# Row sum taken from ScalarE's transposed copies, two tiles exchanged, and a second layer with woven sums and dot products

**Trace summary.** The page is one execution under the profiler, slowest core; times in us unless marked ns, Lnnn a source line. Parts: engine busy times, 40 slices in busy tenths (PEclk is TensorE's granted clock), DMA queues, the critical chain, the costliest instruction groups (busy, mean ns, idle before and its releaser), DMA issues.

```text
span 482.3 us, 6256 instructions
## 1 busy us (share of the span) xinstructions
PE 396.7 (82%) x2070; PEld 282.2 (59%) x2070; DVE 369.0 (77%) x731; ACT 246.0 (51%) x511; POOL 255.4 (53%) x268
## 2 busy tenths in 40 slices
PE   7999999996999989999599977899893622987960
PEld 3888888784878868855466644566681311543430
DVE  4999999987999998888999987884451502999900
ACT  4389777848999997634334234444331202432310
POOL 2344331335888666677765388551477773524430
PEclk9599999999999989999979988999997675999995
DMA  8989998410000233357552266421267674633551
GB/s 326 387 291 370 372 344 278 170 47 1 8 6 6 41 91 91 112 159 228 153 151 83 78 206 204 139 86 66 87 191 204 196 208 94 86 46 44 65 67 22
DMA packets 26996, 70.02 MB, mean 145 GB/s; under 512 B 7892, under 2 KB 8148, under 8 KB 24788
## 3 DMA queue, kind: packets, MB, share of 16 engines
q0 software_dynamic: 13056, 38.45, 30.5%
q1 hardware_dynamic: 13904, 31.16, 18.0%
q10 hardware_dynamic: 4, 0.00, 0.0%
HBM read 52.47 MB, written 17.13 MB: 144 GB/s over the span
## 4 chain that ended last, share of the span: by engine, by line
POOL 21%; DVE 20%; issue 14%; another core or an unknown queue 8%; PE 8%; ACT 2%; DMA 1%; DVEq 0%; POOLq 0%; ACTq 0%
POOL s_shared L1271 8%; PE psum L1349 6%; DVE w_seq L1003 4%; POOL out_dram L1284 4%; DVE s_shared L1044 3%; POOL s_shared L1252 3%; POOL s_rs L1282 3%; DVE s_shared L814 3%; DVE s_shared L812 3%; POOL s_x L1290 2%; DVE h_t L1044 2%; DVE s_shared L821 2%; PE psum L1450 1%; DVE s_x L828 1%
## 5 line engine op out<-in xcount | busy, mean ns | idle before, releaser
L1101 ACT ACTIVATE s_shared<-psum,seq_all 128x320 bf16<-128x320 f32 x192 | 81.7, 573 | 6.8 <-PE psum L1349 4.8
L1349 PE MATMUL psum<-s_shared 128*128 128x198 bf16 x768 | 75.0, 253 | 10.4 <-POOL s_shared L1252 10.3
L1349 PEld LDWEIGHTS psum<-s_shared 128*128 128x128 bf16 x768 | 67.8, 97 | 18.2 <-POOL s_shared L1252 10.7
L563 PE MATMUL psum<-w_seq,hT 128*128 128x272 f32 x256 | 63.8, 405 | 0.4 <-ACT w_seq L424 0.4
L1371 PE MATMUL psum<-w_out,hT 128*128 128x512 f32 x128 | 61.6, 626 | 0.0
L563 PEld LDWEIGHTS psum<-w_seq,hT 128*128 128x128 f32 x256 | 49.4, 197 | 10.4 <-ACT w_seq L424 0.5
L1393 PE MATMUL psum<-w_qk,s_early 128*128 128x257 f32 x240 | 54.5, 379 | 0.0
L1319 POOL DMA_INDIRECT out_dram<-s_x,tab x16 | 26.5, 1659 | 43.6 <-ACT s_x L1180 43.3
L1393 PEld LDWEIGHTS psum<-w_qk,s_early 128*128 128x128 f32 x240 | 44.3, 189 | 6.0
L1271 POOL DMA_INDIRECT s_shared<-seq_dram,tab x30 | 37.5, 1248 | 11.3 <-issue 8.9
L1371 PEld LDWEIGHTS psum<-w_out,hT 128*128 128x128 f32 x128 | 26.3, 206 | 26.4 <-issue 25.4
(11 more groups left out here) (267 smaller groups left out, 770.1 us busy)
## 6 DMA issues: line engine op xcount, KB each, us to landing
adj_ring<-in_adj_dram SPq DMA_DIRECT2D x16, 1024.0 KB, 8.1
seq_dram<-seq_all POOLq DMA_DIRECT2D x16, 264.0 KB, 4.4
x_ring<-in_x_dram SPq DMA_DIRECT2D x16, 256.0 KB, 8.6
h_dram<-h_t SPq DMA_DIRECT2D x16, 256.0 KB
w_seq<-in_L_gnn_W_seq_dram SPq DMA_DIRECT2D x1, 1024.0 KB, 5.5
w_q<-in_L_gnn_W_q_dram SPq DMA_DIRECT2D x1, 1024.0 KB, 13.6
w_k<-in_L_gnn_W_k_dram SPq DMA_DIRECT2D x1, 1024.0 KB, 15.8
w_v<-in_L_gnn_W_v_dram SPq DMA_DIRECT2D x1, 1024.0 KB, 9.3
```

What stands on the lines that cost most here:

```text
L563: last = pe.matmul(bank[2 + 2 * (t % 2) + i][:, 0:SX // 2], hT[:, t % 2, c * P:(c + 1) * P], w_seq[:, c, i * (SX // 2):(i + 1) * (SX // 2) ...
L1101: last = act.activation(ind[i][:, j, PAD:], bank[4 + i][:, 0:LN], ACT.Sign, bias=seq_all[:, j, D + n:D + n + 1])
L1349: last = pe.matmul(acc(i)[:, k, 0:3 * W2], ind[i][:, j, k * P:(k + 1) * P], rhs.rearrange("p t w -> p (t w)"), start=(j == 0 and k != 1), ...
```

**Timings so far.**

- median of 3 runs: 483.32 us (482.95 to 484.42)
- the profiled execution, its span: 484.33 us, 482.3 us
- busy share of the span: PE, DVE, ACT, POOL: 82%, 77%, 51%, 53%
- first layer's loop (200 to 345 us): DVE busy in the 20 us from 220, 240, 260, 280, 300, 320: 18.41, 18.65, 18.65, 15.18, 18.02, 11.51 us
- second layer's row fetches, first issue to end of the last: 348.00 to 399.84 us
- DVE busy in the 20 us from 360, 380, 400, 420, 440: 4.05, 5.98, 12.27, 19.05, 18.42 us
- DVE's last instruction ends: 459.40 us
- ScalarE copy from PSUM, 128x512 and 128x256: 0.60 and 0.38 us

**Task.**

```python
h = relu(layernorm(x))
# layer 0: attention over neighbours, 16 heads of 32
seq = (h @ W_seq).reshape(N, H, DH)
scores = leaky_relu(score1[:, :, None] + score2[:, None, :]) + (1 - adj) * -65500
hidden = einsum('hij,jhd->ihd', softmax(scores), seq).reshape(N, 512)
x = x + elu(hidden @ W_out + b_out)
h = relu(layernorm(x))
# layer 1: dot-product attention; a masked or zero score becomes -10000
z = scale * ((h @ W_q.T + b_q) @ (h @ W_k.T + b_k).T) * adj
z = where(z == 0, -10000, z)
x = x + relu(softmax(z) @ (h @ W_v.T + b_v))
```

**Patch.**

- First layer: VectorE's running sum of h goes. ScalarE copies each transpose in four parts of 128 columns instead of one of 512, each with a sum along its columns; tile 4's transpose, not copied before, is copied too. At the end VectorE adds the 16 partial sums and four small matmuls spread the result; the query of one tile stands ahead of them.
- Tiles 5 and 7 change places, and the fetches are dealt out anew.
- Work of VectorE (the product with the weights, or the next scores) goes between the statistics and the wait for GpSimd's inverse root.
- Second layer: adds of a tile alternate with dot products of a later one, the last two tiles with each other; ScalarE writes some bases earlier.

```diff
...
 FULL = 4 + 1
-SEQ = [0, 1, 6, 8, 10, 5, 2, 7, 3, 9, 4, 11, 12, 13, 14, 15]
+SEQ = [0, 1, 6, 8, 10, 7, 2, 5, 3, 9, 4, 11, 12, 13, 14, 15]
 TURN = {t: k for k, t in enumerate(SEQ)}
 AHEAD = {0: 0, 1: 1, 6: 2, 8: 4, 10: 6, 2: 8, 3: 9}
 AHEAD_SLOTS = [(t, s) for t in AHEAD for s in range(SLOTS[t])]
 LATE = {5: 0, 7: 8, 9: 13, 11: 17, 12: 0, 14: 2, 13: 4, 15: 8}
 FREED_BY = {12: 5, 14: 5, 13: 5, 15: 7}
 H1T_FREE = {2: 2, 3: 2, 4: 3, 5: 3, 6: 4, 7: 4, 8: 6, 9: 8}
-GROUPS = [(6, 8, 10), (5,), (7,), (9,), (11,), (12, 14), (13, 15)]
+HEAVY = [k for k in range(T) if SLOTS[SEQ[k]] > 1]
+GROUPS = [(6, 8, 10), (7,), (5,), (9,), (11,), (12, 14), (13, 15)]
 SCORES_AT = {2: 1, 4: 2, 6: 3, 8: 4, 9: 5, 10: 6}
 PLACE = {t: p for p, t in enumerate(t for g in GROUPS for t in g)}
 SCORE = {t: sum(SLOTS[i] for i in PLACE if PLACE[i] < PLACE[t]) for t in PLACE}
-GATHER = {0: ((5, 6, 8), (7, 0, 2)), 1: ((7, 2, 5),), 2: ((9, 0, 3),), 3: ((9, 3, 4), (11, 0, 2)), 4: ((11, 2, 3),),
-          5: ((12, 0, 2),), 6: ((14, 0, 2),), 7: ((13, 0, 3),), 8: ((15, 0, 3),)}
+GATHER = {0: ((5, 0, 3),), 1: ((5, 3, 6),), 2: ((5, 6, 8),), 3: ((9, 0, 3),), 4: ((9, 3, 4), (11, 0, 2)),
+          5: ((11, 2, 3),), 6: ((12, 0, 2), (14, 0, 2)), 7: ((13, 0, 3),), 8: ((15, 0, 3),)}
 X_LATE = {0: (4,), 1: (5,), 2: (6,), 3: (7,), 6: (8, 9), 7: (10, 11), 8: (12, 13), 9: (14,), 10: (15,)}
...
 ROW1 = {t: sum(SLOTS[i] for i in SEQ1[:p]) for p, t in enumerate(SEQ1)}
-EXP1_AT = {2: 1, 4: 2, 8: 3, 11: 4}
-BASES_AT = {0: (1, 2, 3), 1: (4,), 3: (5, 6, 7), 5: (8, 9), 9: (10, 11, 12), 10: (13,), 12: (14, 15)}
-WEIGHTS_AT = {0: 1, 3: 2, 5: 3, 9: 4, 12: 5}
+EXP1_AT = {2: 1, 3: 2, 7: 3, 12: 4}
+BASES_AT = {0: (1, 2, 3, 4), 2: (5, 6), 3: (7,), 5: (8, 9), 8: (10, 11), 9: (12, 13), 13: (14, 15)}
+WEIGHTS_AT = {0: 1, 2: 2, 5: 3, 8: 4, 13: 5}
 STORED = T
...
         assert at <= SHARED
-        h_acc = spare[2]
+        col = spare[2][:, 0:C * T].rearrange("p (c t) -> p c t", c=C)
+        col_sum = spare[2][:, C * T:C * T + C]
         e = [bout_bc[:, :], u_bias_bc[:, 0:D]]
...
 
-                def aggregate(k):
+                def aggregate(k, tile=None):
                     t = SEQ[k]
...
                     w = sc[:, o:o + K, :].unsqueeze(3).to_broadcast([P, K, H, DH])
-                    step(dve.tensor_tensor(rows, rows, w, ALU.mult))
+                    dve.tensor_tensor(rows, rows, w, ALU.mult).then_inc(weighed, 1)
+                    if tile is not None:
+                        norm_bias(tile)
+                    dve.wait_ge(weighed, HEAVY.index(k) + 1)
                     last = dve.tensor_tensor(hb, G(t)[:, 0, 0:D], G(t)[:, 1, 0:D], ALU.add)
...
 
-                def accumulate(t):
-                    dve.wait_ge(h1_done, t + 1)
-                    if t == 0:
-                        dve.tensor_copy(h_acc[:, :], h_t[:, 0, :]).then_inc(summed, 1)
-                    else:
-                        dve.wait_ge(summed, t)
-                        dve.tensor_tensor(h_acc[:, :], h_acc[:, :], h_t[:, t % 2, :], ALU.add).then_inc(summed, 1)
-
                 def lone_totals(b):
...
                 aggregate(3)
-                for k in range(1, T + 2):
-                    if k - 1 < T:
-                        residual(k - 1)
-                    if 0 <= k - 2 < T:
-                        accumulate(k - 2)
+                for k in range(1, T + 1):
+                    residual(k - 1)
                     if k - 1 in SCORES_AT:
                         normalise(SCORES_AT[k - 1])
                     if k <= 2:
                         lone_totals(k - 1)
-                    if k - 1 < T:
+                    behind = k >= 2 and k + 2 in HEAVY and k not in SCORES_AT and k - 1 not in SCORES_AT
+                    if k in SCORES_AT and k - 1 not in SCORES_AT and k > 2:
+                        scores(SCORES_AT[k])
+                        norm_bias(k - 1)
+                    elif not behind:
                         norm_bias(k - 1)
                     if k == 4:
                         lone_rows(0)
                     if k == 6:
                         lone_rows(1)
-                    if k in SCORES_AT:
+                    if k in SCORES_AT and (k - 1 in SCORES_AT or k == 2):
                         scores(SCORES_AT[k])
                     if k >= 2 and k + 2 < T:
-                        aggregate(k + 2)
+                        aggregate(k + 2, k - 1 if behind else None)
                     if k == 6:
                         lone_rows(2)
 
                 dots = [0]
 
-                def dot(t):
+                def dot(t, lo=0, hi=TOP):
                     dve.wait_ge(got[t], 32 * SLOTS[t])
                     dve.wait_ge(u_copied, U_NO[TURN[t]] + 1)
-                    for s in range(SLOTS[t]):
+                    for s in range(lo, min(hi, SLOTS[t])):
                         dots[0] += 1
...
 
+                adds = [0]
+                last_add = {}
+
+                def add_row(t, s):
+                    h = hb[POS1[t] % 4]
+                    if s == 0:
+                        dve.wait_ge(base_ready, POS1[t] + 1)
+                    else:
+                        dve.wait_ge(row_added, last_add[t])
+                    ins = dve.scalar_tensor_tensor(h, row(t, s), z[:, t, s:s + 1], h, ALU.mult, ALU.add)
+                    if s == SLOTS[t] - 1:
+                        ins.then_inc(agg_ready, 1)
+                    else:
+                        adds[0] += 1
+                        last_add[t] = adds[0]
+                        ins.then_inc(row_added, 1)
+
                 def aggregate1(t):
-                    p = POS1[t]
-                    h = hb[p % 4]
-                    dve.wait_ge(base_ready, p + 1)
                     for s in range(SLOTS[t]):
-                        last = dve.scalar_tensor_tensor(h, row(t, s), z[:, t, s:s + 1], h, ALU.mult, ALU.add)
-                        if s < SLOTS[t] - 1:
-                            step(last)
-                        else:
-                            last.then_inc(agg_ready, 1)
+                        add_row(t, s)
+
+                def aggregate_and_dot(t, u, lo=0, hi=TOP):
+                    hi = min(hi, SLOTS[u])
+                    for i in range(max(SLOTS[t], hi - lo)):
+                        if i < SLOTS[t]:
+                            add_row(t, i)
+                        if lo + i < hi:
+                            dot(u, lo + i, lo + i + 1)
 
                 dve.memset(none[:, :], NONE).then_inc(none_set, 1)
                 step(dve.memset(z[:, :, :], 0.0))
+                dve.wait_ge(h1T_done, T)
+                dve.tensor_reduce(col_sum, col, AX_X, ALU.add).then_inc(summed, 1)
                 constants(0, EARLY)
...
                 normalise1(0)
-                for t in range(4):
-                    aggregate1(t)
-                dot(8)
-                dot(10)
+                aggregate1(0)
+                dot(8, 0, 1)
+                aggregate1(1)
+                dot(8, 1, 2)
+                aggregate1(2)
+                dot(10, 0, 1)
+                aggregate1(3)
+                dot(10, 1, 2)
                 scores1(1)
                 constants(EARLY, T)
                 dot(12)
                 normalise1(1)
-                aggregate1(6)
-                dot(14)
+                aggregate_and_dot(6, 14)
                 scores1(2)
-                aggregate1(8)
+                aggregate_and_dot(8, 11)
                 normalise1(2)
-                aggregate1(10)
-                dot(11)
-                dot(13)
-                aggregate1(12)
-                dot(15)
-                dot(9)
-                aggregate1(14)
+                aggregate_and_dot(10, 13)
+                aggregate_and_dot(12, 15)
+                aggregate_and_dot(14, 9)
                 scores1(3)
                 dot(7)
                 normalise1(3)
-                aggregate1(11)
-                dot(5)
-                aggregate1(13)
+                aggregate_and_dot(11, 5, 0, 3)
+                aggregate_and_dot(13, 5, 3, 6)
+                aggregate_and_dot(15, 5, 6, 8)
                 scores1(4)
-                aggregate1(15)
+                aggregate1(9)
                 normalise1(4)
-                aggregate1(9)
-                aggregate1(7)
-                aggregate1(5)
+                for s in range(SLOTS[5]):
+                    if s < SLOTS[7]:
+                        add_row(7, s)
+                    add_row(5, s)
 
...
                         act.wait_ge(u_done, t - EARLY + 1)
-                    act.activation(h1T(t), bank[1], ACT.Copy).then_inc(h1T_done, 1)
+                    for c in range(C):
+                        last = act.activation(h1T(t)[:, c * P:(c + 1) * P], bank[1][:, c * P:(c + 1) * P], ACT.Copy,
+                                              accum_out=col[:, c, t:t + 1])
+                    last.then_inc(h1T_done, 1)
 
...
                         copy_u(U_AT[k])
```

(29 more changed lines are left out.)

**After the run.** Run time went up by 0.78%.

The changed kernel takes 488.48 us (median of 15 runs, 483.64 to 490.96) against 484.42 us (median of 15, 482.95 to 485.26): a ratio of 1.0078, 95% interval 1.0057 to 1.01. It is slower by 0.8%, where 2.6% faster was forecast; less than 2% either way counts as the same here. The ratio is of the fast runs and leaves out the slowest of the 15 as disturbed. Its profiled execution took 487.08 us with a span of 485.5 us, 3.2 us above the span before.

The account below looks back on a forecast made before the run. VectorE was taken to pace the first layer and a dense stretch of the second. Savings of 6.5 + 4 + 2 = 12.5 us off 483.3 gave 470.8 us, likely between 461 and 480.5.

Parts of the forecast that it names:

- VectorE sets the pace: First layer, 220 to 280 us: VectorE busy about 18.6 of every 20 us; dropping its running sum saves 6.5 us.
- Bases written a step earlier: Second layer: earlier ScalarE bases let about 8 us of VectorE work leave 407 to 459 us; half counted, 4 us.
- The gap with no named cause: Second layer: the 21.08 us gap before the base that VectorE's adds at 407.21 us await; it may stay.
- Weaving saves 2 us: Second layer, VectorE: alternating independent adds saves 0.07 us an add, 2 us for 32 adds.
- The tail behind VectorE stays: End of the kernel: what follows VectorE's last work was taken as unchanged, with no saving or cost counted.
- The way to the other side: First layer: four ScalarE copies for one add 10 us in all, the gap stays; about 488 us; slower had chance 0.09.

**Why the prediction was wrong.**

The forecast was 470.8 us, 12.5 us off, as 6.5 for the first layer, 4 for bases written earlier and 2 for woven adds. The time rose by 0.8%, from 484.4 to 488.5 us.

**Main cause.** In the second layer VectorE was not what had to be relieved. While GpSimd issues 40 indirect row fetches in a row, the signals that TensorE sends on finishing come up to 38 us late (done at 362.2 us by the profile, seen at 400.6), so in the changed kernel ScalarE and TensorE stand still until the fetches are over; after that TensorE makes the remaining 15 products, nearly all back to back, and sets the end. With the new order, no product but the first was made before the stream's end in the changed kernel's profile, where the kernel before had made two more. The second layer's new order alone, put into the kernel before, cost 0.93% (489.84 us); the first layer's part alone, with half a loop less in the dense branch that these inputs never enter, gave 0.95% (481.15 us). What was gained before the fetches was lost behind them; both parts together, with that shorter branch, cost 0.43% (486.9 us), so the two do not add up exactly. With the shorter branch, a pause of 2.3 us in the stream brought ScalarE's copy from 400 to 364 us and the time from 486.9 to 476.0 us; with three waits, 6.1 us in all, it fell to 464.9 us. The same waits took the kernel before from 484.3 to 468.2 us. That the stream of fetches makes the signals late is shown by these runs. What inside the chip does it is not, nor whether the end of the issuing or GpSimd's wait lets them through.

**A second part is the place of code.** TensorE's larger program pushes the code behind a skipped branch out of what is loaded, and its final branch waits for a 16 KB instruction fetch: it takes 3.64 us instead of 0.40, and 3.3 us more pass between the last drain and the span's end (4.0 against 0.7). Half a loop less in the branch that is never entered took the fetch out of the span and brought the ratio from 1.0078 to 1.0043 (the intervals overlap a little); six matmuls more there put it into the kernel before and cost 0.56% (0.34 to 0.77%). The page "Runtime: NRT & Kernel Launch" of the Trainium skill, section "Instruction fetch mechanics", says that a taken branch to a page that is not loaded forces a fetch first; the traces agree, and give the cost here.

**Step by step.**

- *"VectorE sets the pace" in the first layer, 6.5 us.* The mechanism was right, the size was not: 3.7 us by the start of the fetches, 0.95% by the time. At the eighth tile's statistics the changed kernel was 4.6 us ahead, with the heavy tile 5 already done in both. Then the fetches that were dealt out anew, four with two loads of x in one turn of GpSimd, came ahead of its inverse root, which stood 2.8 and 3.8 us behind the statistics in two turns, where it had been 0.3 and 2.9. VectorE waited 2.11 and 3.69 us for it (and 1.02 us for a load of x). The lead at the statistics was 3.0 us behind these turns and 2.2 at the least; the fetches started 3.7 us earlier:

```profile
281.41 0.16 DVE L928 SCALAR_TENSOR_TENSOR s_nm<-s_mv,s_rs 128x1 f32<-128x1 f32 x1 [2.11 <-POOL s_rs L1304]
282.93 0.69 DVE L913 SCALAR_TENSOR_TENSOR s_x<-psum,s_x 128x512 f32<-128x512 f32 x1 [1.02 <-DMA s_x<-in_x_dram,tab]
...
289.82 0.16 DVE L928 SCALAR_TENSOR_TENSOR s_nm<-s_mv,s_rs 128x1 f32<-128x1 f32 x1 [3.69 <-POOL s_rs L1304]
```

- *Bases written a step earlier let 8 us of work leave VectorE's dense stretch, half of it counted.* This step failed. One base did come earlier, by 19 us (358.86 instead of 378.27); the next stood behind a copy that waited for TensorE's late signal, and came at 402.57 us. The gap with no named cause was taken as a risk for half of a saving; the signals behind it, and the products that they left to TensorE, set the end.
- *Weaving saves 2 us.* VectorE did end earlier, 456.3 instead of 459.4 us, and nothing came of it: it waited 3.02 us for a base that stands behind TensorE, and TensorE's last product moved by 0.3 us. With three waits in the stream of both kernels, the whole change was worth about 3 us (464.9 against 468.2), the first layer's share, though VectorE ended 6.8 us earlier. As signals were late again near the end of both, what the new order is worth without late signals stays open.
- *The tail behind VectorE stays.* It did not: the last product ended 8.0 us after VectorE before, 10.8 us after the change, and the instruction fetch came on top. With the three waits it was 8.0 and 11.8 us. As the last two tiles are woven, the last but one is ready only shortly before the last: TensorE waited 4.15 us for it, where its only wait there had been 1.05 us for the last, and its next product took 5.29 instead of 3.60 us while the granted clock had fallen (0.76 from 453 to 460 us). This is read from the traces; no run leaves only these two tiles unwoven.
- *The way to the other side, slow ScalarE copies with sums.* It named about 488 us, and that the time came out there is luck. The four copies with their sums took about 1.1 us a tile from first start to last end instead of 0.60, but the first layer's part alone, with these copies in it, made the kernel faster, so they are not the cause of the rise.

What stays open: why the late signals let two products through under the old order in two profiles and none under the new one. One execution of the old order, that of the kernel before with the longer unused branch, made none either before its stream paused. Each trace is of one execution, and the changed kernel's times spread over 7.3 us (483.64 to 490.96), those of the kernel before over 2.3.

**What to carry to other kernels.**

When every engine is idle and the gap is put down to "remote" or "issue", compare the end of the instruction that sends the signal with the start of the one that waits for it, before any saving behind the gap is counted: here 35 us lay between them. Where a long run of indirect DMAs from GpSimd overlaps with signals between other engines, try breaking it with a short wait: here three waits gave 16 us in the kernel before. And count the work left on every engine when such a gap ends; the one with most of it (here 15 products of 4.09 us) sets the end.

**What the runs showed of the hardware.**

- TensorE's increments were seen 12 to 38 us late in the changed kernel's stream of indirect fetches (357.7 to 369.8, 361.7 to 397.1, 362.2 to 400.6 us), 5 to 21 us late in that of the kernel before (361.7 to 366.5, 384.7 to 405.9 us), and within 2 to 5 us once a stream paused. For about the first 7 to 12 us of a stream, or of one resumed, they passed at once. ScalarE's signal to TensorE passed at once inside the stream (kernel before: copy ended 378.38, TensorE started 378.43 us). VectorE's signals to itself could be late there too (kernel before: one instruction ended 385.35, the next, which waits for it, started 389.73 us). What holds them was not seen. "Perfetto Trace Analysis" of the Trainium skill, section "Per-engine timelines", puts the propagation of the signal behind an instruction's reported end, without a length; the traces here have 12 to 38 us between TensorE's reported end and the recorded increment inside the changed kernel's stream.
- After the idle stretch TensorE ran at a granted clock of 0.50, 1.2 GHz, from 398 to 403 us: the first product took 6.06 us, the next, at 1.00, 3.60.
- A ScalarE copy with a sum is two instructions in the changed kernel's trace: 286 ns for 128 columns and 218 ns to read the accumulator, in part at the same time.
